# A loop of two periods per pass against thirty periods written out, in an attention kernel

### What is the reference?

```python
v   = group_norm(x, groups=32, eps=1e-5)            # over tokens and the channels of a group
qkv = v @ qkv_w.T + qkv_b
qkv[..., :768]  += v @ la_q.T @ lb_q.T              # low-rank additions to q and v
qkv[..., 1536:] += v @ la_v.T @ lb_v.T
attn = (q * hd ** -0.5) @ k.T                       # 12 heads of 64, 196 tokens
attn = attn + rel_h[..., :, None] + rel_w[..., None, :]   # q times tables of relative positions
out  = softmax(attn) @ v
x    = x + out @ proj_w.T + proj_b
```

### Which lines change?

The hardware loop in `walk` goes. A Python loop emits the thirty periods one after the other, for every engine; the number of the period, its parity and its half are plain numbers then, so that `wait` takes its first branch and every wait compares with a constant. Steps, their order and buffers are the same.

```diff
@@ def walk(eng, steps, middle, loop_pairs):
     steps("lead", lead, [], Turn(-1, 1, -1))
     steps("first", first, lead, Turn(0, 0, 0))
-    with eng.Fori(0, loop_pairs // 2) as it:
-        steps("loop", middle, middle, Turn(it * 2 + 1, 1, it))
-        steps("loop", middle, middle, Turn(it * 2 + 2, 0, it + 1))
+    for q in range(1, loop_pairs + 1):
+        steps("loop", middle, middle, Turn(q, q % 2, q // 2))
     n = loop_pairs + 1
     steps("last", last, middle, Turn(n, n % 2, n // 2))
     steps("tail", tail, last, Turn(n + 1, (n + 1) % 2, (n + 1) // 2))
```

### Where does the old version spend its time?

One profiled execution on the slowest core, in us unless ns is written; L12 is line 12 of the kernel. 1 busy time (PEld: TensorE's weight loads), 2 busy tenths in 40 slices (PEclk: granted clock), 3 DMA queues, 4 the chain that ended last, 5 costly groups with the idle time before them and its releaser, 6 DMA issues.

```text
span 3655.2 us, 86177 instructions
## 1 busy us (share of the span) xinstructions
PE 3465.1 (95%) x32612; PEld 2322.6 (64%) x32612; DVE 2573.0 (70%) x6042; ACT 2016.5 (55%) x5459; POOL 35.7 (1%) x65
## 2 busy tenths in 40 slices
PE   5799999999999999999999999999999999999997
PEld 3556666666666666666666666666666666666665
DVE  6677777677776767777677776767767677776764
ACT  1566555555555555555555555556555555555553
POOL 0000000000000000000000000000000000000000
PEclk9899999999999999999999999999999999999998
DMA  4145555555555545555555555555555455555544
GB/s 118 36 99 111 105 102 111 100 106 108 101 107 108 107 98 114 98 104 110 106 105 107 98 113 100 107 103 110 98 111 108 99 106 108 99 117 100 109 92 93
DMA packets 992693, 377.46 MB, mean 103 GB/s; under 512 B 922307, under 2 KB 972483, under 8 KB 992206
## 3 DMA queue, kind: packets, MB, share of 16 engines
q1 hardware_dynamic: 976366, 333.63, 46.5%
q10 hardware_dynamic: 15840, 37.38, 3.5%
HBM read 86.61 MB, written 38.54 MB: 34 GB/s over the span
## 4 chain that ended last, share of the span: by engine, by line
PE 84%; DVE 7%; issue 3%; ACT 3%; DMA 0%; POOL 0%; SPq 0%; DVEq 0%; POOLq 0%
PE ring L615 43%; PE ring L685 20%; PE score L658 8%; PE o_ps L672 6%; PE ring L693 3%; ACT prob L741 2%; PE ring L682 2%; PE ring L638 2%; DVE split L855 2%; DVE row_max L832 1%; DVE rel_sb L824 1%; DVE split L846 1%; DVE xT L803 1%; DVE q_lo L799 1%; DVE k_lo L799 0%
## 5 line engine op out<-in xcount | busy, mean ns | idle before, releaser
L615 PE MATMUL ring<-xn_hi,w_hi 128*128 128x392 f16 x3456 | 1156.0, 334 | 38.2 <-DVE rel_sb L824 33.3
L615 PE MATMUL ring<-xn_lo,w_hi 128*128 128x392 f16 x3456 | 1152.9, 334 | 0.0
L615 PE MATMUL ring<-xn_hi,w_lo 128*128 128x392 f16 x3456 | 1151.3, 333 | 0.0
L741 ACT ACTIVATE prob<-score,neg_max,exp_scale 98x196 f32<-98x196 f32 x1536 | 768.9, 510 | 487.7 <-DVE neg_max L836 480.0
L855 DVE SCALAR_TENSOR_TENSOR split<-prob,row_inv,split 98x196 f16<-98x196 f32 x1536 | 544.4, 417 | 12.4
L615 PEld LDWEIGHTS ring<-xn_hi,w_hi 128*128 128x128 f16 x3456 | 341.5, 99 | 296.8 <-DVE rel_sb L824 37.3
L685 PE MATMUL ring<-w_hi,o_hi 128*98 128x384 f16 x1536 | 501.5, 327 | 0.0
L685 PE MATMUL ring<-w_hi,o_lo 128*98 128x384 f16 x1536 | 501.5, 327 | 0.0
L685 PE MATMUL ring<-w_lo,o_hi 128*98 128x384 f16 x1536 | 501.5, 326 | 0.0
L615 PEld LDWEIGHTS ring<-xn_hi,w_lo 128*128 128x128 f16 x3456 | 342.5, 99 | 244.2 <-issue 14.8
L615 PEld LDWEIGHTS ring<-xn_lo,w_hi 128*128 128x128 f16 x3456 | 342.1, 99 | 226.2 <-issue 12.2
(11 more groups left out here) (121 smaller groups left out, 4908.1 us busy)
## 6 DMA issues: line engine op xcount, KB each, us to landing
y_sb<-in_x SPq DMA_DIRECT2D x256, 147.0 KB
out<-y_sb SPq DMA_DIRECT2D x256, 147.0 KB
x_sb<-in_x ACTq DMA_DIRECT2D x31, 1176.0 KB
rel_q<-rel_sb SPq DMA_DIRECT2D x128, 147.0 KB, 2.8
stage<-in_L_conv_qkv_w SPq DMA_DIRECT2D x3, 2304.0 KB, 18.9
turned<-split SPq DMA_TRANSPOSE x384, 4.0
v_tok<-v_split SPq DMA_TRANSPOSE x192, 3.3
stage<-in_L_conv_proj_w SPq DMA_DIRECT2D x1, 2304.0 KB, 20.0
```

Source lines behind the costliest of these rows:

```text
L615: last = T.matmul(ring[:, bank, 0:NT], w[:, c, 128 * j:128 * j + 128], xx[:, t.par, c, :], start=(c == 0 and part == 0), stop=(c == CT - 1 ...
L741: last = A.activation(prob[:, step[3], head, half, :], score[0:HALF, head, TOK * half:TOK * half + TOK], ACT.Exp, bias=neg_max[:, step[3], ...
```

### How long did it take before?

| | |
|---|---|
| median of 3 runs | 3666.34 us (3666.13 to 3676.65) |
| profiled execution | 3656.87 us, span 3655.2 us |
| mean granted TensorE clock | 0.979 |
| TensorE matmuls busy | 3465.1 us (95%), x32612 |
| VectorE busy | 2573.0 us (70%), x6042 |
| ScalarE busy | 2016.5 us (55%), x5459 |
| DMA queues of kind "instruction" | 300 packets, 4.92 MB and 187 packets, 1.53 MB |
| chain that ended last | PE 84%, DVE 7%, issue 3%, ACT 3% |

### Did it help?

Change in run time: -1.7%.

| | before | after |
|---|---|---|
| median | 3666.24 us (4 runs) | 3606.11 us (4 runs, 3603.15 to 3609.09) |
| ratio, 95% interval | | 0.983 (0.9809 to 0.9851) |
| profiled execution | 3656.87 us, span 3655.2 us | 3603.43 us, span 3601.9 us |
| mean granted TensorE clock | 0.979 | 0.985 |

The kernel is 60.1 us faster by the medians, 1.6%. The profiled executions lie only 53.4 us apart: the profiled one of before was 9.4 us quicker than its kernel's median, and quicker than each of the 30 other executions of that kernel on record.

The account below looks back on a forecast made before the run. The prediction took the kernel to be bound by TensorE where the change acts; fourteen branches back at 5.1 us each make 71 us, so 3666.3 - 71 = 3595 us, with a range of 3583 to 3612 us.

Parts of the forecast that it names:

- the difference of the halves: Loop pass in two halves: the one with the branch back takes 111.80 us, the straight one 106.70; 5.1 us saved per branch.
- Waits on constants bring nothing: Waits in the loop: constants instead of registers bring nothing more, as the straight half leaves TensorE idle only 1.92 us.
- The 1.9 us wait for VectorE: TensorE's 1.92 us idle time in the straight half: it stays, and the 4.68 us stop partly hid it at the boundary.
- the straight halves: Halves of a loop pass without the branch back, 106.70 us each: no adjustment needed, since every period would become a straight one.
- 71 us in all: Whole loop: fourteen branches back at 5.1 us each save 71 us, all on the path that sets the end.
- The loss at a branch is TensorE's alone: At the branches back: only TensorE's stop was counted, 4.68 us, 14 times, 62.4 us in all.
- The rival: Long stream can't be supplied without stops: 30 period starts stall instead of 14, 3748 us; chance 0.03 for slower by over 0.3%.

### Why was the prediction right, and where its sum was too large?

The main cause of the outcome: at each of the loop's 14 branches back TensorE stood still for about 4.4 us (62.4 us in all), while it fetched code anew, and then ran its next matmuls partly at 1.2 GHz; written out, the stream has no such stop. With TensorE alone left in the loop of two periods the kernel took 3658.1 us, against 3606.1 us for the full change and 3666.2 us before. With four branches left in place of 14, on all engines and with every wait of the loop on a register, it took 3624.7 us, with four stops.

Point by point:

- *A branch back costs TensorE the difference of the halves, 111.8 - 106.7 = 5.1 us.* Right for this body. With TensorE alone in the loop the same two lengths stood in turn. TensorE's code transfers fell by three packets per branch, 42 in all, when the loop went. It is no fixed price: with six periods per pass a branch added 3.0 to 3.3 us to its period.
- *Waits on constants bring nothing.* Right within what can be seen, though no run changed the waits alone. The loop of six periods per pass, with all its waits on a register, had already gained 42.5 us, and a straight period with register waits is 0.07 us longer than one with constants, some 2 us for thirty. The kernel that was meant to test it, thirty periods inside a loop of one pass (3604.4 us), turned out to hold constants only.
- *The 1.9 us wait for VectorE stays, and had been hidden at the branches.* Right: 18 such waits, 33.3 us, became 32 waits, 57.7 us.
- *All thirty periods become straight ones of 106.6 us; the straight halves need no adjustment; 71 us in all.* This is the term that was mis-sized. The gain was 60.1 us. The straight half of the loop kept the full clock behind its wait for VectorE in 14 of 15 cases; in the stream of straight periods the clock fell behind that same wait in 12 of 29. A period with a fall is 108.25 us long, one without 106.57 us, so the falls cost 12 x 1.68 = 20 us; before, one of the 15 straight halves had a fall. The even periods grew from 106.75 to 107.23 us on average, which the prediction had ruled out. Another 4 us are mostly short waits of the first scores for the copied relative terms, up to 0.6 us in a few periods. Filling the wait with 1.9 us of repeated matmuls took the falls away and gave 3582.0 us, 24.1 us below the change; so the missing part hung on that wait. Measured against the profiled execution of before, whose 29 periods took 3165.8 us, the ideal is 29 x 106.57 = 3090.5 us, and 24.1 us of the 75.3 were given back.
- *3666.3 - 71 = 3595 us, 11 us from the measured 3606.1 us.* That the forecast came so near is partly luck, since the sum mixes two executions. The 5.1 us per branch were read in the profiled one, which took 3656.9 us, and were taken off the median. From the profiled execution they lead to 3656.9 - 71 = 3586 us, and the profiled one after took 3603.4 us, 17 us more. The 26 executions of before that were measured beside the experiments had a mean clock of 0.975 to 0.978 against its 0.979. So the clock was low for longer in them, probably by falls in their straight halves too, but no trace of them was kept.
- *The loss at a branch is TensorE's alone.* The prediction took this for granted, and it doesn't matter for the sum when all loops go, but it isn't so. With TensorE alone straight the kernel took 3633.9 us, 28 us more than with all straight; with ScalarE straight too, 3660.1 us. VectorE's own stops, 62.0 us in 14, then reached TensorE. The parts don't add up: TensorE straight alone gives 33 us, all others straight alone 9 us, both together 61 us, which fits stops that lie at the same place and hide one another.
- *The rival, a stop at each of thirty period starts for want of code.* Not seen: the row of stops without a cause has vanished, and the straight stream moves less code in total, 258 and 115 packets against 300 and 187.

What made the clock fall in some periods and not in others, with a wait of about 1.85 us ahead of each, isn't told by any run: with the thirty periods written out inside a loop of one pass it fell in 13 of the 29.

### What carries over to other kernels?

A loop with a long body can cost a stop of some microseconds for each branch back. The row of waits that nothing releases, with its count equal to the passes less one, and the long branch instruction on the engine's queue are where to read it; fewer and longer passes give most of the gain (10 of 14 branches gave 43 of 60 us) at a fraction of the code. Write the loop out on all engines or on none: with TensorE alone still looping 52 of the 60 us were lost again, with VectorE, SyncE and GpSimd still looping 54. When a stop goes, look at the waits that it hid: here a wait of 1.9 us remained, and the half clock behind it cost 20 us, which repeated matmuls won back. And look in the trace whether an experiment's kernel holds what it was written to hold: a loop of one pass left no wait on a register.

### What did the runs show of the hardware?

- A taken branch back over a body of two periods stopped TensorE for 4.1 to 4.8 us, and over a body of six for 3.3 to 3.6 us, with three more code packets of 16 KB each time; VectorE stopped 4.4 us on average in one run, up to 5.2, and ScalarE 1.96 us at one branch of another. The Trainium skill, "Advanced Engine Details and Errata", section "Control Flow Timing", has about 51 ns for a branch and 108 ns for a comparing one; TensorE's branches back took 4.5 us by the median in the kernel before, some forty times as long, and the measurement decides for a body of this length. Its exit took 83 ns, and VectorE's branches 55 to 72 ns.
- How long an engine stops at its branch can depend on which others branch with it: with TensorE straight, VectorE's 14 stops of 4.4 us were there once ScalarE was straight too, and not while ScalarE looped.
- TensorE's wait of 1.85 us was followed by matmuls at 1.2 GHz in 12 of 29 periods, at 1.68 us each; with the wait at 0.35 us this occurred in none of 29. 1.9 us of work that nobody needs made the kernel 24.1 us faster.
